# Token layer of a five-layer kernel: loop of two sequences written out with four in flight, scores by row groups of 32

**Trace summary.** One profiled execution on the slowest core, in us unless ns is written; L12 is line 12 of the kernel. 1 busy time (PEld: TensorE's weight loads), 2 busy tenths in 40 slices (PEclk: granted clock), 3 DMA queues, 4 the chain that ended last, 5 costly groups with the idle time before them and its releaser, 6 DMA issues. The chain is left out here.

```text
span 4744.7 us, 71528 instructions
## 1 busy us (share of the span) xinstructions
PE 3500.2 (74%) x23803; PEld 2672.9 (56%) x23804; DVE 2636.6 (56%) x7587; ACT 1594.7 (34%) x3152; POOL 2145.1 (45%) x2285
## 2 busy tenths in 40 slices
PE   5488888888888699999996315773877776799970
PEld 4355655565556366666664214552666665688860
DVE  5455555455555366666664589114676766445552
ACT  3132333233233256656663103221222221354440
POOL 0444444444444344444442100771247676766666
PEclk6688888898888799999997555776988888799995
DMA  4100000000000440000000300443001011666662
GB/s 143 32 16 14 10 15 14 10 15 14 12 12 6 193 172 1 1 1 1 1 1 16 100 0 1 98 77 80 1 16 36 30 35 44 188 213 204 204 203 57
DMA packets 230791, 271.90 MB, mean 57 GB/s; under 512 B 44555, under 2 KB 156139, under 8 KB 230507
## 3 DMA queue, kind: packets, MB, share of 16 engines
q1 hardware_dynamic: 184618, 206.62, 13.6%
q0 software_dynamic: 45952, 62.46, 6.0%
HBM read 129.27 MB, written 139.49 MB: 57 GB/s over the span
## 5 line engine op out<-in xcount | busy, mean ns | idle before, releaser
L2549 POOL DMA_INDIRECT pair_rows<-f_n,f_slots x384 | 378.7, 986 | 160.2 <-issue 108.9
L2561 POOL DMA_INDIRECT f_gath<-done_rows,f_slots x384 | 362.4, 944 | 177.5 <-issue 115.2
L420 POOL DMA_INDIRECT t_q_top<-q_rows,t_top_col x272 | 301.2, 1107 | 108.9 <-issue 108.9
L1084 POOL TENSOR_TENSOR w_qk<-w_t 128x512 f32<-128x512 f32 x128 | 162.7, 1271 | 387.6 <-DVE w_t L1355 387.6
L676 ACT ACTIVATE t_probs<-t_bank,t_low 102x512 f32<-102x512 f32 x256 | 175.9, 687 | 471.1 <-DVE t_low L785 471.1
L785 DVE TENSOR_REDUCE t_low<-t_bank 102x1 f32<-102x512 f32 x256 | 175.8, 687 | 211.9 <-PE t_bank L534 205.2
L1377 DVE CUSTOM_DVE_ANT_0 w_masked<-w_bank,w_win_mask 128x128 f32<-128x128 f32 (+1 forms) x512 | 162.0, 354 | 222.7 <-PE w_bank L1176 222.7
L428 POOL TENSOR_TENSOR t_rstd<-t_mean_var,t_eps 128x4 f32<-128x4 f32 x64 | 12.9, 202 | 599.8 <-DVE t_mean_var L752 599.8
L534 PE MATMUL t_bank<-t_kT,t_q_diag 128*102 128x512 f32 x512 | 263.7, 607 | 21.6 <-DVE t_q_diag L777 21.6
L1280 ACT ACTIVATE w_probs<-w_masked,w_bias,w_root 128x128 f32<-128x128 f32 (+1 forms) x512 | 252.7, 542 | 74.2 <-DVE w_bias L1381 74.2
L2639 PE MATMUL f_bank<-d_mid,d_inv 128*128 128x128 f32 x768 | 177.9, 330 | 70.3 <-ACT d_mid L2878 70.3
(11 more groups left out here) (435 smaller groups left out, 9543.9 us busy)
## 6 DMA issues: line engine op xcount, KB each, us to landing
pair_rows<-w_zeros SPq DMA_DIRECT2D x80, 512.0 KB, 6.6
f_xg<-pair_rows SPq DMA_DIRECT2D x160, 256.0 KB
done_rows<-f_yg SPq DMA_DIRECT2D x160, 256.0 KB
q_xT<-in_xT SPq DMA_DIRECT2D x32, 256.0 KB, 2.7
q_rows<-q_q SPq DMA_DIRECT2D x32, 256.0 KB, 2.8
t_xT<-in_xT SPq DMA_DIRECT2D x32, 256.0 KB, 2.7
t_x<-in_x SPq DMA_DIRECT2D x32, 256.0 KB, 3.1
sum<-r_zeros SPq DMA_DIRECT2D x16, 512.0 KB, 5.8
```

The costliest lines, as they stand in the source:

```text
L420: pool.indirect_dma_start(out=q_top[u][0:TOP, h * HD0:(h + 1) * HD0], out_offset=None, in_=dram["q_rows"], in_offset=bass.IndirectOffsetOn ...
L1084: nc.gpsimd.tensor_tensor(qk[u][:, t, w, :], t1[u][:, r % 2, :, :].rearrange("p h c -> p (h c)"), t2[u][:, r % 2, :, :].rearrange("p h c - ...
L2549: pool.indirect_dma_start(out=keep.pair_rows[c], out_offset=bass.IndirectOffsetOnAxis(ap=slots[:, t * TOP_K + k:t * TOP_K + k + 1], axis=0 ...
L2561: pool.indirect_dma_start(out=gath[t % GATHERED][:, k, :], out_offset=None, in_=keep.done_rows[c], in_offset=bass.IndirectOffsetOnAxis(ap= ...
```

**Starting point.**

- median of 3 executions: 4747.08 us (4742.11 to 9796.64)
- the profiled execution: 4746.4 us, span 4744.7 us
- PE, weight loads, DVE, ACT, POOL busy: 74%, 56%, 56%, 34%, 45% of the span
- mean granted clock of PE in the span: 0.841

**Computes.**

```python
q = q * mask[..., None]                                   # the top 102 queries of each head
scores = jnp.einsum('bhld,bhmd->bhlm', q, k) * scale
probs = jax.nn.softmax(scores, axis=-1)
attn = jnp.einsum('bhlm,bhmd->bhld', probs, v)
attn = attn.transpose(0, 2, 1, 3).reshape(B, L, D)
attn_out = attn @ o_w + o_b
h1 = _layernorm(x + attn_out, ln1_g, ln1_b)
ff = jax.nn.relu(h1 @ f1_w + f1_b) @ f2_w + f2_b
h2 = _layernorm(h1 + ff, ln2_g, ln2_b)
fused = h2 + attn_out
y = fused.transpose(0, 2, 1)
y = jax.lax.conv_general_dilated(y, conv_w, window_strides=(1,), padding=[(1, 1)], dimension_numbers=('NCH', 'OIH', 'NCH')) + conv_b[None, :, None]
y = jax.nn.relu(y)
y = y.reshape(B, D, L // 2, 2).max(axis=-1)
return y.transpose(0, 2, 1)
```

**Patch.** The loop is written out in 34 turns; turn i projects keys and values of sequence i+1 (n), does scores and weighted sums of i (b), places the outputs and normalises i-1 (o), and does the lower half of the feed-forward and the convolution of i-2 (f). PSUM is dealt out anew: four banks for scores (and for the first feed-forward product), one for turned probabilities, one mixed, one for each of two sequences. The queries are spread to two blocks instead of eight: even heads keep rows 0 to 15 of each group of 32, odd heads rows 16 to 31. Four products over 32 contraction rows each follow each other, each into a bank of its own. Most buffers behind the weighted sums are single where they were double. Each engine's program is put in a new order.

```diff
-def turns(eng, turn):
-
-    turn((0, 0), None)
-    turn((1, 0), (0, 0))
-    with eng.Fori(0, PAIRS - 1) as p:
-        turn((0, p + 1), (1, p))
-        turn((1, p + 1), (0, p + 1))
-    turn(None, (1, PAIRS - 1))
...
-        q_diag = two("q_diag", [P, H0, TOP])
+        q_diag = two("q_diag", [P, 2, TOP])
-        probs = two("probs", [P, 2, L])
-        probsT = two("probsT", [P, 2, LT, TOP])
+        probs = sb("probs", [P, H0, L])
+        probsT = sb("probsT", [P, 2, LT, TOP])
...
-        bank = [[ctx.enter_context(nc.psum_tensor(f"t_bank{u}{k}", [P, 512], F32)) for k in range(4)]
-                for u in range(2)]
+        score_bank = [ps(f"score{j}") for j in range(4)]
+        turned_bank = ps("turned")
+        mixed_bank = ps("mixed")
+        sums_bank = [ps(f"sums{u}") for u in range(2)]
...
+        HEADS = (0, 2, 4, 6, 1, 3, 5, 7)
+        HALF_HEADS = H0 // 2
+
+        def seq(i):
+            return i if 0 <= i < B else None
+
+        def all_turns(turn):
+
+            for i in range(-1, B + 2):
+                turn(seq(i + 1), seq(i), seq(i - 1), seq(i - 2))
...
+                def turn(n, b, o, f):
+                    following = None if b is None else seq(b + 2)
+                    if following is not None:
+                        take_columns(following)
+                        gather(following, range(4))
+                    if f is not None:
+                        inverse_root(2 * f + 1)
+                        gain_shift_2(f)
+                    if following is not None:
+                        gather(following, range(4, 6))
+                    if b is not None:
+                        shift_x(b)
+                    if following is not None:
+                        gather(following, range(6, H0))
+                    if o is not None:
+                        inverse_root(2 * o)
+                        gain_shift_1(o)
+                        shift_h1(o)
...
-                def score(u, p, h):
-                    if h == 0:
-                        pe.wait_ge(q_diag_ready[u], p + 1)
-                        pe.wait_ge(kT_ready[u], p + 1)
-                    if h >= 2:
-                        pe.wait_ge(probs_ready[u], START + H0 * p + h - 1)
-                    nc.tensor.matmul(bank[u][h % 2][0:TOP, :], q_diag[u][:, h, :], kT[u][:, :],
-                                     start=True, stop=True).then_inc(scores_done[u], 1)
-
...
+                def score(i, half):
+                    u = i % 2
+                    if half == 0:
+                        pe.wait_ge(q_diag_ready, i + 1)
+                        pe.wait_ge(kT_ready, i + 1)
+                        if i >= 2:
+                            pe.wait_ge(ff_act, 2 * (i - 1))
+                            pe.wait_ge(ff_dve, 2 * (i - 1))
+                    else:
+                        pe.wait_ge(probs_ready, H0 * i + HALF_HEADS)
+                    for j in range(HALF_HEADS):
+                        part = slice(2 * HD0 * j, 2 * HD0 * (j + 1))
+                        nc.tensor.matmul(score_bank[j][0:TOP, :], q_diag[u][part, half, :], kT[u][part, :],
+                                         start=True, stop=True).then_inc(scores_done[j], 1)
+
+                def turn_probs(i, m):
+                    pe.wait_ge(probs_ready, H0 * i + m + 1)
+                    if H0 * i + m:
+                        pe.wait_ge(probsT_ready, H0 * i + m)
                     for t in range(LT):
-                        ins = nc.tensor.transpose(bank[u][2][:, t * TOP:(t + 1) * TOP],
-                                                  probs[u][0:TOP, h % 2, t * P:(t + 1) * P],
+                        ins = nc.tensor.transpose(turned_bank[:, t * TOP:(t + 1) * TOP],
+                                                  probs[0:TOP, m, t * P:(t + 1) * P],
                                                   keep.ident[0:TOP, 0:TOP])
+                    ins.then_inc(probs_turned, 1)
...
+                def place_outputs(i):
+
+                    pe.wait_ge(place_ready, H0 * (i + 1))
+                    pe.wait_ge(parts_ready, i + 1)
+                    pe.wait_ge(kT_ready, min(i + 3, B))
...
-                def turn(a, b):
-                    if a:
-                        turn_queries(*a)
-                        project(*a)
-
-                    for s in range(H0 + 2):
-                        if a and s < H0:
-                            score(*a, s)
-                        if a and s == 1:
-                            mean_value(*a)
-                        if a and 1 <= s <= H0:
-                            turn_probs(*a, s - 1)
-                        if a and s >= 2:
-                            sum_values(*a, s - 2)
-                        if b and s == TURN_H1:
-                            turn_h1(*b)
-                        if b and s == FF_LOW:
-                            up(*b, (0, 1))
-                        if b and s == FF_HIGH:
-                            up(*b, (2, 3))
-                        if b and s == FF_DOWN:
-                            down(*b)
-                    if a:
-                        place_outputs(*a)
-                    if b:
-                        turn_fused(*b)
-                    if a:
-                        turn_attention(*a)
-                    if b:
-                        convolve(*b)
-                    if a:
-                        project_out(*a)
-                    if b:
-                        turn_pooled(*b)
+                def turn(n, b, o, f):
+                    if b is not None:
+                        score(b, 0)
+                    if f is not None:
+                        down(f)
+                    if b is not None:
+                        turn_probs(b, 0)
+                    if n is not None:
+                        project_keys(n)
+                    if b is not None:
+                        sum_values(b, 0)
+                        turn_probs(b, 1)
+                    if o is not None:
+                        place_outputs(o)
+                    if b is not None:
+                        sum_values(b, 1)
+                        score(b, 1)
+                        turn_probs(b, 2)
+                    if o is not None:
+                        turn_attention(o)
+                    if b is not None:
+                        mean_value(b)
+                        sum_values(b, 2)
+                        turn_probs(b, 3)
+                    if o is not None:
+                        project_out(o)
+                    if b is not None:
+                        sum_values(b, 3)
+                        turn_probs(b, 4)
+                    if f is not None:
+                        turn_fused(f)
+                    if n is not None:
+                        project_values(n)
+                    if b is not None:
+                        sum_values(b, 4)
+                        turn_probs(b, 5)
+                    if f is not None:
+                        convolve(f)
+                    if b is not None:
+                        sum_values(b, 5)
+                        turn_probs(b, 6)
+                    if o is not None:
+                        turn_h1(o)
+                    if n is not None:
+                        turn_queries(n, b, f)
+                    if b is not None:
+                        sum_values(b, 6)
+                    if o is not None:
+                        up(o, (0, 1))
+                    if b is not None:
+                        turn_probs(b, 7)
+                    if o is not None:
+                        up(o, (2, 3))
+                    if f is not None:
+                        turn_pooled(f)
+                    if b is not None:
+                        sum_values(b, 7)
...
+                def raise_scores(i, m):
+                    h = HEADS[m]
+                    act.wait_ge(low_ready, H0 * i + m + 1)
+                    if i:
+                        act.wait_ge(probs_turned, H0 * (i - 1) + m + 1)
+                    nc.scalar.activation(probs[0:TOP, m, :], score_bank[m % HALF_HEADS][0:TOP, :], ACT.Exp,
...
+                def spread_queries(i):
+
+                    dve.wait_ge(qT_done, i + 1)
                     nc.vector.tensor_tensor(
+                        q_diag[i % 2][:, :, :], mixed_bank[:, 0:TOP].unsqueeze(1).broadcast_to([P, 2, TOP]),
+                        side_mask[:, :].unsqueeze(2).broadcast_to([P, 2, TOP]),
+                        ALU.mult).then_inc(q_diag_ready, 1)
...
+                def least_score(i, m):
+
+                    j, h = m % HALF_HEADS, HEADS[m]
+                    dve.wait_ge(scores_done[j], 2 * i + m // HALF_HEADS + 1)
+                    nc.vector.tensor_reduce(low[i % 2][0:TOP, h:h + 1], score_bank[j][0:TOP, :], AX.X,
+                                            ALU.min).then_inc(low_ready, 1)
...
+                def turn(n, b, o, f):
+                    if o is not None:
+                        divide(o)
```

(289 more changed lines are left out.)

481 lines of the change are left out of this document (188 added, 293 removed).

**Effect.** Faster: a run takes 7.9% less time than it did.

| | before | after |
|---|---|---|
| median | 4745.59 us (4 runs) | 4370.69 us (4 runs, 4368.14 to 4374.82) |
| ratio | | 0.9213 (95%: 0.9195 to 0.9231) |
| span of the profiled execution | 4744.7 us | 4367.5 us |
| mean turn of the stage (starts of the reciprocal on DVE, without the turns at its ends) | 43.75 us | 31.29 us |
| last store of the stage into `keep_h` starts at | 1599.1 us | 1222.6 us |

The kernel became 375 us faster. The last store of the changed stage starts 376.5 us earlier, so next to nothing is won or lost in the later layers. One execution of the kernel before (9796.64 us) is left out of the ratio.

A forecast was written before the change was run, and what follows sets the result against it. TensorE sets the changed stage's pace: a turn becomes 36.9 - 1.5 - 3.1 + 2 = 34.3 us, 9.5 less; times 32 is 304 us, less 12 of drain, some 292 saved, about 4450. Predicted 4440 us, range 4320 to 4550.

The forecast's parts named there:

- Waits of PE: Changed stage: idle PE of 7.0 us a turn, over half one 3.8 us wait, falls to 2 us with four sequences in flight.
- The low clock behind the wait: Products behind the division-and-split wait: six convolution instructions give back 1.3 us a turn, with the transposes about 1.5.
- The scores: Score products of the changed stage: each four heads take five passes instead of eight, saving about 3 us a turn.
- The deeper pipeline: End of the changed stage: the deeper pipeline adds about 12 us of drain.
- The feared end: Changed stage: row groups run serially, single banks and buffers restore 7 us of waits; turn stays 43.9 us, about 4760 us.
- a full overlap of the scores: Score products in the changed stage: fourfold overlap would save 6 us instead of 3, bringing about 4360 us.

**Why the prediction was right, and which of its terms were not.**

The forecast was 4440 us, range 4320 to 4550, faster by over 2%; 4370.69 was measured. Direction and range held; the saving was 375 us where about 300 had been forecast. (The forecast's own sum gives 4747 - 292 = 4455 us; for the step to 4440 it gives no reason.)

The main cause of the outcome is TensorE: it sets the pace of the stage before and after, and the new order of work with four sequences in flight fills its longest wait, 3.8 us a turn for a division and a split on VectorE, and thereby also keeps its clock up. The new order with the scores left as products over 128 rows took 4497.84 us, 247 of the 375 us. Putting a wait at that place back, by moving the split later on VectorE (5.46 us a turn), took the kernel from 4370.69 to 4566.09 us, with the turn's granted clock down from 1.00 to 0.86. The rest, 127 us, is the scores of four heads side by side on distinct rows. What the other parts of the new order are worth, the banks and the single buffers among them, was not tried one by one.

Point by point, for a turn that took 43.6 us before and takes 30.75 after at full clock:

- Waits of PE were to fall from 7.0 to 2 us. They are 2.04: 1.4 for the output sum, 0.6 for the norm. Right in its reason; the 2 us that were to remain had not been worked out from any row, so the close agreement is luck.
- The low clock behind the wait was to give back 1.5 us, sized from one convolution instruction against the up projection of the same shape. Mis-sized: PE's busy time fell by 8.2 us, of which 4.63 is the scores, so about 3.6 is the clock (with the new order and full-row scores a full-clock turn is busy 33.34 us instead of 36.93). The whole 8.2 us stretch behind the wait ran at 0.53, not just the convolution and the transposes. About 0.5 us of it is lost again on average, as some turns after still run partly at the lower level (32.3 to 33.6 us; mean 31.29).
- The scores were to save 3.1 us, because a head's second fp32 pass had to follow its first on the same rows with issue in order, five passes' time instead of eight. This step failed. The four first passes run together and then the four second ones: 1.05 us for eight passes, where full rows take 3.49, 3.3 times less. With the scores put back to products over 128 rows, PE had 4.63 us more work a turn, but a full-clock turn grew by only 3.2 us, since PE then waits 1.4 us less, and the kernel by 4.0 us a turn with the lower clock of some turns.
- The deeper pipeline was to cost 12 us of drain. From the last score pass to the last store of the stage it is 72.5 us (1150.1 to 1222.6) instead of 54.5 (1544.6 to 1599.1), 18 more.
- The feared end, 4760 us with row groups one behind another and the waits back, did not come. The waits did not come back, and the row groups did run side by side. With all four products on one set of 32 rows (six heads' scores left out) the passes did run one behind another, and the same order took 4676.37 us; it is the distinct rows that let them overlap.

Together: a mean turn lost 43.75 - 31.29 = 12.5 us, not 9.5; times 32 that is 399, less 18 of drain 381, near the measured 375. The forecast's figure for a full overlap of the scores, 4360 us, lies nearest to the result by cancelling errors: it counted 6.2 us a turn for the scores, where PE's work shrank by 4.63, and 1.5 for the clock, where 3.6 less 0.5 came.

**What to carry to other kernels.**

Read a wait of TensorE together with the granted clock behind it: when a split on VectorE was moved later, so that TensorE waited for it, the added idle time (4.0 us a turn) was only 60% of what the wait cost (6.8 us). Products over few rows are worth their masks and layout when four of them with distinct rows are issued together; one at a time they made the kernel before slower by 159 us. When a serial piece is made shorter, look for the next wait in the turn: here the scores' shorter work uncovered 1.4 us of waiting for the output sum, of 4.6 us saved.

**What the runs showed of the hardware that was not expected.**

Serial products over 32 rows went with a lower clock though TensorE was busy. With eight of them one behind another on the same rows, the 5.3 us behind the first such group ran at a granted clock of 0.68; behind eight serial products over 128 rows in the same place the clock stayed 1.00. Nearly every turn came to 0.83. In the kernel before, the change to such products one head at a time brought a turn's clock from 0.88 to 0.79, and the fall to 0.50 came behind 17.54 us without idle time of TensorE. Whether the rows in use or the change between the two forms does it was not tried.

The clock also falls without a long wait: with the new order and scores over 128 rows, turns with 0.6 us of idle PE ran at 0.87 to 0.91 three times in seven. In three such turns in a row the first stretch at the lower level began at the end of the small bf16 products that place the outputs, or just behind them. In the other four turns the same products stand in the same place and the clock stays 1.00, so they alone do not decide it; the cause was not isolated.
